# Expert stage: both transpositions of a tile placed next to each other in its middle

### Which function is being tuned?

```python
x = L0_attn_x                                  # (16, 512, 128) float32
x = _layernorm(x + _L0_attn_ref(x, ...))       # attention: q, k, v, softmax, projection
x = _layernorm(x + _L0_ffn_ref(x, ...))

def _L0_ffn_ref(x, ...):
    ...
    capacity = max(MIN_CAP, math.ceil(S / E * CAP_FACTOR))      # S = 8192 tokens, E = 8: 1024
    residual = x.reshape(S, M)
    attn_out = layer_norm(residual, attn_nw, attn_nb)
    combine, dispatch = top1_gate(attn_out, wg, capacity)
    dispatched = jnp.einsum('sec,sm->ecm', dispatch, attn_out)
    h = jax.nn.gelu(jnp.einsum('ecm,emi->eci', dispatched, inter_w) + inter_b[:, None, :], approximate=True)
    expert_out = jnp.einsum('eci,eim->ecm', h, output_w) + output_b[:, None, :]
    moe_out = jnp.einsum('sec,ecm->sm', combine, expert_out)
    rh = jax.nn.gelu(attn_out @ res_inter_w + res_inter_b, approximate=True)
    res_mlp_out = rh @ res_output_w + res_output_b
    coef = jax.nn.softmax(attn_out @ res_coef, axis=-1)
    out = res_mlp_out * coef[:, :1] + moe_out * coef[:, 1:]
    return (out + residual).reshape(Bx, Tx, M)
```

### What was edited?

On TensorE, `turn(t + 1)` goes from the start of step `t` to the point behind the second up and down groups, directly ahead of `back(t - 2)`. On ScalarE, `s_norm(t + 1)`, which reads what was turned, goes from the start of the step to directly ahead of `e_copy(t - 2)`. On VectorE, `s_split(t + 1)` goes from the start of the step to behind the second split of `h`. Nothing else changes.

```diff
--- before.py
+++ after.py
@@ -1080,8 +1080,6 @@
                 pe.wait_ge(r_kept, KEPT)
 
                 def step(t, e, k):
-                    if real(t + 1):
-                        turn(t + 1, (k + 1) % 4)
                     for c in range(IC):
                         if real(t):
                             up(t, e, k, c)
@@ -1090,6 +1088,8 @@
                             res_up(pe, EARLY, EARLY % 2, c)
                         if real(t - 1):
                             down(t - 1, e if k % 2 else e - 1, (k - 1) % 4, c)
+                        if c == 1 and real(t + 1):
+                            turn(t + 1, (k + 1) % 4)
                         if c == 1 and real(t - 2):
                             back(t - 2)
 
@@ -1142,8 +1142,6 @@
                 s_norm(0, 0)
 
                 def step(t, e, k):
-                    if real(t + 1):
-                        s_norm(t + 1, 1 - k % 2)
                     if isinstance(t, int) and t == NT - 1:
                         res_high(act, EARLY, EARLY % 2)
                         bias_in(act, EARLY, EARLY % 4)
@@ -1157,6 +1155,8 @@
                     if isinstance(t, int) and t == NT:
                         for c in range(2):
                             res_gelu(act, EARLY, EARLY % 2, c)
+                    if real(t + 1):
+                        s_norm(t + 1, 1 - k % 2)
                     if real(t - 2):
                         e_copy(t - 2, k % 2)
                     if real(t):
@@ -1226,13 +1226,13 @@
                 s_split(0, 0)
 
                 def step(t, e, k):
-                    if real(t + 1):
-                        s_split(t + 1, 1 - k % 2)
                     if isinstance(t, int) and NT - 1 <= t <= NT:
                         res_low(ve, EARLY + t - (NT - 1), (EARLY + t - (NT - 1)) % 2)
                     if real(t):
                         for c in range(IC):
                             h_split(t, k % 2, c)
+                            if c == 1 and real(t + 1):
+                                s_split(t + 1, 1 - k % 2)
                             if c == 1 and k % 2 == 0 and more(e + 1):
                                 prepare(e + 1, 1 - k // 2)
                             if c == 1 and k % 2 == 1 and more(e + 1):
```

### What does the profiler show before the change?

How to read it: one execution, slowest core, us unless ns; L and a number is a source line. 1 busy time by engine, 2 the same in 40 slices (tenths; PEclk the granted TensorE clock), 3 DMA queues, 4 the chain that set the end, 5 groups by cost and what they waited for, 6 DMA issues and landing times.

```text
span 407.0 us, 8067 instructions
## 1 busy us (share of the span) xinstructions
PE 391.4 (96%) x2279; PEld 314.0 (77%) x2279; DVE 329.6 (81%) x1157; ACT 310.5 (76%) x641; POOL 281.9 (69%) x292
## 2 busy tenths in 40 slices
PE   8999999999999999988999999999999999999991
PEld 7667777777677777756888888888877899999991
DVE  4858888878888888886439999999996468998994
ACT  4888687888887778878858888888877776877761
POOL 3255787888888878775730666666657739999993
PEclk9999999999999999999999999999999999999998
DMA  7771255552121111400034133343111043334312
GB/s 231 268 268 50 80 183 176 175 172 66 42 66 47 44 35 33 136 5 9 11 95 143 44 108 92 93 119 96 57 40 46 15 129 102 106 105 134 128 52 78
DMA packets 27086, 39.48 MB, mean 97 GB/s; under 512 B 4718, under 2 KB 10861, under 8 KB 27042
## 3 DMA queue, kind: packets, MB, share of 16 engines
q1 hardware_dynamic: 22512, 34.58, 26.6%
q0 software_dynamic: 4096, 4.08, 3.4%
q10 hardware_dynamic: 434, 0.31, 0.3%
HBM read 22.16 MB, written 21.23 MB: 107 GB/s over the span
## 4 chain that ended last, share of the span: by engine, by line
PE 72%; POOL 7%; issue 6%; ACT 6%; DVE 5%; DMA 2%; POOLq 0%; SPq 0%; DVEq 0%; ACTq 0%
PE bank L183 11%; PE bank L433 8%; POOL slots_dram L255 5%; PE bank L1064 4%; PE bank L1056 4%; PE bank L1066 4%; PE bank L1054 4%; PE bank L1055 4%; PE bank L1065 4%; PE bank L473 3%; PE bank L165 3%; PE bank L167 3%; PE bank L166 3%; PE bank L422 3%; ACT rows L602 2%
## 5 line engine op out<-in xcount | busy, mean ns | idle before, releaser
L1180 POOL DMA_INDIRECT moe_dram<-e_out,s_in x64 | 67.9, 1062 | 50.6 <-ACT e_out L1119 34.5
L255 POOL DMA_INDIRECT slots_dram<-rows,slot_all x64 | 63.2, 988 | 27.7 <-issue 15.5
L183 PEld LDWEIGHTS bank<-res_out,h 128*128 128x128 f32 x448 | 57.6, 191 | 4.4
L172 ACT ACTIVATE h<-bank,vecs 128x512 f32<-128x512 f32 x64 | 43.3, 684 | 21.4 <-PE bank L167 21.4
L433 PE MATMUL bank<-probT,x_in 128*128 128x512 f32 x128 | 57.9, 594 | 0.9 <-issue 0.8
L183 PE MATMUL bank<-res_out,h 128*128 128x128 f32 x448 | 58.2, 275 | 0.0
L596 ACT ACTIVATE prob<-bank,nmax 128x512 f32<-128x512 f32 x64 | 43.2, 686 | 18.0 <-DVE nmax L719 18.0
L1108 ACT ACTIVATE h<-bank,vecs 128x512 f32<-128x512 f32 x64 | 43.9, 689 | 10.4 <-PE bank L1056 7.5
L1378 POOL TENSOR_SCALAR res<-y,mean,rs 128x128 f32<-128x128 f32 x56 | 48.1, 869 | 2.4 <-issue 2.0
L1221 DVE TENSOR_TENSOR hL<-h,hH 128x512 fp32r<-128x512 f32 x64 | 45.9, 717 | 2.2
L622 ACT ACTIVATE probT<-bank 128x512 f32<-128x512 f32 x64 | 35.6, 593 | 11.0 <-PE bank L473 10.6
(11 more groups left out here) (187 smaller groups left out, 1024.0 us busy)
## 6 DMA issues: line engine op xcount, KB each, us to landing
slots_dram<-empty_t SPq DMA_DIRECT2D x4, 1056.0 KB, 8.7
s_in<-slots_dram SPq DMA_DIRECT2D x16, 264.0 KB, 2.8
xt_in<-x_T SPq DMA_DIRECT2D x16, 256.0 KB, 3.6
x_in<-x_tok SPq DMA_DIRECT2D x16, 256.0 KB, 2.8
moe_dram<-zero_t SPq DMA_DIRECT2D x4, 1024.0 KB
moe<-moe_dram SPq DMA_DIRECT2D x16, 256.0 KB, 2.8
out<-res SPq DMA_DIRECT2D x14, 256.0 KB, 2.0
wi_in<-inter_w SPq DMA_DIRECT2D x8, 256.0 KB, 3.2
```

Of the source, the lines that this page charges most:

```text
L172: act.activation(h2[:, u, c], psum[c][:], ACT.Gelu_apprx_tanh, bias=res_bias[:, c:c + 1])\
L183: mm = pe.matmul(R, h2[:, u, c, j * P:(j + 1) * P], res_out[:, c], start=False, stop=(c == IC - 1), skip_group_check=True)
L255: po.indirect_dma_start(out=slots_dram, out_offset=bass.IndirectOffsetOnAxis(ap=slot_all[:, b, j:j + 1], axis=0), in_=rows[:, b, j], in_of ...
L1180: po.indirect_dma_start(out=moe_dram, out_offset=bass.IndirectOffsetOnAxis(ap=s_in[:, t % RING, j, D:D + 1].bitcast(U32), axis=0), in_=e_o ...
```

### How fast was the old version?

| | |
|---|---|
| time, median of 3 runs | 408.49 us (408.38 to 408.94) |
| the profiled execution | 408.79 us, span 407.0 us |
| PE busy, whole span | 391.4 us (96%) |
| VectorE busy, whole span | 329.6 us (81%) |
| ScalarE busy, whole span | 310.5 us (76%) |
| 240 to 260 us of the span: PE, VectorE, ScalarE, GpSimd busy | 20.00, 19.48, 16.99, 13.14 us |
| the same stretch, granted TensorE clock | 1.00 |
| `hH` cast L1219 and `hL` subtraction L1221 (VectorE), mean | 452 ns, 717 ns |
| GELU L1108 (ScalarE), mean | 689 ns |

### What happened to the run time?

New time over old: 1.0166, so slower.

The changed kernel takes 416.21 us (median of 6 runs, 415.1 to 416.88), the kernel before 408.72 us in the same comparison: the two medians lie 7.5 us apart. The ratio estimated from all these runs is 1.0166, 95% interval 1.015 to 1.0182, by which the change costs 6.8 us (6.1 to 7.4 us). The spans of the six runs, 413.2 to 415.0 us with a median of 413.9 us, against 407.0 us before, fit the smaller figure. The profiled execution took 415.68 us.

What follows compares the result with a forecast made beforehand. The prediction took TensorE, never idle in the expert stage, as the bound: 408.49 us plus 4.0 us of bank waits plus a 1.9 us start stall gave 414.4 us; it predicted 414.3 us, range 412.3 to 415.9.

Steps and rivals of the forecast that it cites:

- The main cause: Expert stage, tiles 2 to 14: down matmuls wait until ScalarE empties the one-bank accumulator; 0.31 us each, 4.0 us in all.
- the single wait: Start of expert stage: TensorE ends the first tile near 214.45, second tile's operand split near 216.4; about 1.9 us stall.
- The term that was mis-sized: Gap before the first down group in tiles 2 to 14: next matmul 0.54 us later, not 0.23; 13 x 0.31 = 4.0 us.
- TensorE never idles: Expert stage before the change, about 211 to 318 us: TensorE always busy, about 6.41 us for a tile with both turns.
- Later tiles: Turned rows are split about 5.8 us into a 6.7 us tile, so VectorE's path should not bind again; no time added.
- Joining saves nothing: TensorE, middle of a tile: at equal pitch, joining the two groups of four transposes saves nothing, so only new waits count.
- The strongest way to another end: Eight transposes in a row run 0.4 us per tile shorter, 6 us over 15 tiles, about 408.4 us; faster 0.02, same 0.03.

### Why was the prediction right in its mechanism and short in size?

The forecast was 414.3 us (412.3 to 415.9), 5.8 us slower. Measured: 6.8 us slower by the ratio (1.0166; 6.1 to 7.4 us), 7.5 us by the two medians. The median of the six runs, 416.21 us, lies 0.3 us above the forecast's upper end.

**The main cause: one accumulator bank, and the filler between two tiles gone.** The forecast said that the down groups accumulate in one bank, that TensorE must not start the next tile's down group before ScalarE has emptied it, and that the input turn (0.36 us) plus one up group (0.7 us) fill this time. Without the turn 0.31 us would stay open in tiles 2 to 14. This was right: the trace of the changed kernel has 13 new gaps of 0.52 to 0.54 us where the pitch is 0.23 us. With only TensorE's turn back at the start of the step they vanished and the kernel took 411.17 us, 2.0 us over the kernel before. With the turn left in the middle and a second up group put ahead of the first down group they vanished too, at 410.80 us, 1.4 us over it. So it is the missing filler, whichever work it is; of the 6.6 us that the expert stage grew (from 109.25 to 115.87 us), these tiles are 4.7 us, and the other 1.9 us are the single wait below. The Trainium skill, page "PSUM — Partial Sum Buffer", section "Engine vs sequencer instructions", says that matmuls start and complete in program order, even where a weight load overlaps; the trace agrees: TensorE stood for 0.31 us in front of the down group at 250.60, although the second up group, written behind it, could have run there, as it did without a gap in the kernel with two up groups first.

**The term that was mis-sized.** The forecast put 0.31 us for each gap, 4.0 us for 13. The pitch of the tiles rose by 0.36 us (6.41 to 6.77 us), 4.7 us for 13. The matmul behind a wait takes 0.31 us to the next start in place of 0.23 us. This stands already in the trace of the kernel before, in a late step that had the gap; I had read only the gap ahead of it:

```profile
304.68 0.47 PE L1064 MATMUL bank<-hH,woH 128*128 128x512 f32 x1
...
304.99 0.40 PE L1065 MATMUL bank<-hH,woL 128*128 128x512 f32 x1
```

Gap and matmul behind it make 0.38 us; slightly quicker matmuls behind the joined transpositions gave 0.02 us of it back. The forecast also said that TensorE never idles in the stage before the change, while the last steps have such gaps, as the forecast itself used; this did not bear on the sum.

**The single wait: right in size, its reason too narrow.** The forecast was one wait of 1.9 us at the start, since the second tile's operand is now split on VectorE behind two splits of `h` of the first tile. The trace shows 1.77 us, and 0.11 us behind it. But with the first step alone put back as before the change, the kernel took 414.95 us, 5.9 us over the kernel before (5.1 to 6.7 us), and the stage grew by 6.0 us where this reason asks for 5 us: the wait was 1.53 us, at the start of the third tile. And with the new order only from step 8 on it was 0.31 us. It is a debt of VectorE, a lag behind TensorE that comes due when its split is put later. The first tile has no down groups; TensorE passes it in 3.2 us, while VectorE needs 5.9 us for a tile, so VectorE is furthest behind there. The casts of `s_f` of two tiles in a row, in the kernel before:

```profile
218.63 0.42 DVE L1212 CAST sH<-s_f 128x512 fp32r<-128x512 f32 x1
...
224.55 0.42 DVE L1212 CAST sH<-s_f 128x512 fp32r<-128x512 f32 x1
```

In the old order the next tile's operand goes ahead of two splits of `h`, 2.1 to 2.3 us of work, and comes in time in spite of the lag; in the new order it comes behind them, and TensorE pays the lag once, wherever the order is switched. Only part of the fall from 1.53 to 0.31 us comes from a smaller lag: the operand is ready 7.49 us after the first up group of the step begins (214.30 to 221.79) in the one kernel and 7.00 us (259.21 to 266.21) in the other, 0.5 us less. The other 0.7 us come from TensorE, which had 6.01 us of its own time in the early step and 6.75 us in the late one, as the late one has output transpositions and a bank wait.

**Later tiles are not bound by this path.** The forecast said that from the third tile on the operand is split early enough, and that VectorE gets room. Right. In a middle tile of the changed kernel VectorE ends the split of the next tile at 255.36 (254.67 + 0.69), and TensorE wants it at 256.40, 1.0 us later. VectorE even waits 0.5 us a tile for GELU. It becomes a limit only once the bank waits are gone: with two up groups ahead of the first down group VectorE let TensorE wait a little in five tiles.

**Joining saves nothing.** The forecast said that eight transpositions in a row take TensorE as long as two groups of four. Right at the place: 1.80 us in both orders. The matmuls further behind run slightly quicker: with the bank waits removed, the tiles without another wait took 6.35 us in place of 6.41 us. The strongest way to another end, 0.4 us a tile saved by the joining, did not come; it was also reckoned over 15 tiles, while only 13 steps have both turns, which would have made it 5.2 us and not 6.

**What stays open.** The stage's growth of 6.6 us and the time's of 6.8 us agree within the interval; whether the rest comes from the stages around it was not tried, and neither was why the two medians lie 7.5 us apart.

### What carries over to other kernels?

Before work is moved out of a place, ask what it hides there. Between the last write into an accumulator bank and its next use an engine needs other work at least as long as the emptying (here 1.22 us from the start of the last matmul, 249.38, to the start of the next one, 250.60). One up group fills 0.7 us of it; the four transpositions, which seemed free to move, filled the rest. The last tile of a loop, where such work is missing already, shows in the old trace what the change will do; read there the gap and the first instruction behind it. When an order is changed on an engine that lags, count one wait, as long as its lag exceeds what the waiting engine still has to do, and don't take it for a matter of the first iteration.

### What did the runs show of the hardware that was not expected?

A matmul whose weight load starts only just ahead of it takes 0.08 us more until the next one starts. Behind a wait, in the timeline of the changed kernel:

```profile
250.56 0.19 PEld L1064 LDWEIGHTS bank<-hH,woH 128*128 128x128 f32 x1 [0.54 <-issue]
250.67 0.19 PEld L1065 LDWEIGHTS bank<-hH,woL 128*128 128x128 f32 x1
```

The load starts at 250.56, 0.04 us ahead of its matmul at 250.60, and the next matmul follows 0.30 us later. For the matmul at 250.90 it started at 250.67, 0.23 us ahead. The same stands behind each group of transpositions, where nothing waits; in the kernel before:

```profile
259.16 0.19 PEld L1054 LDWEIGHTS bank<-sH,wiH 128*128 128x128 f32 x1
259.19 0.48 PE L1054 MATMUL bank<-sH,wiH 128*128 128x512 f32 x1
...
259.50 0.40 PE L1055 MATMUL bank<-sH,wiL 128*128 128x512 f32 x1
```

That the late load is the cause is argued from these rows and not shown. By them, fewer, longer waits are cheaper than many short ones.

VectorE's work for a tile is not a fixed time. The same cast of `s_f`, by the view of its line, of the kernel before and then of the changed one:

```profile
L1212 DVE CAST sH<-s_f x16: 420/576/581, 209.8 to 300.8; 128x512 fp32r<-128x512 f32 x16
```

```profile
L1212 DVE CAST sH<-s_f x16: 420/427/430, 210.0 to 308.3; 128x512 fp32r<-128x512 f32 x16
```

The columns are least, median and longest duration in ns. Before the change the median was 576 ns, after it 427 ns. In the kernel before, VectorE takes 5.92 us for a tile up to 224.55, while GpSimd issues nothing (its first scatter of the outputs starts at 225.71), then 6.16 to 6.25 us for the next three tiles and 6.37 to 6.44 us after that, with four scatters in each tile and without idle time. The lengthening goes with a scatter that is under way: of the 16 casts of `s_f` the 12 that begin 0.32 to 0.33 us before a scatter's end take 573 to 581 ns, the four without a scatter 420 to 427 ns. In the traces of the two kernels and of the five variants, 182 of 560 casts of `s_f` and `h` in the expert stage take over 500 ns, and every one of them began while a scatter was under way; not every cast that began so was lengthened. In the changed kernel no cast of `s_f` meets more than the last 0.05 us of a scatter. The Trainium skill, page "SBUF — State Buffer", section "SBUF: two separate sides", says that VectorE and GpSimd share one pair of ports by an exclusive lock, which whoever starts first holds for its whole instruction while the other is fully blocked; on VectorE's side it names instructions in a mode that uses both port pairs, or with two inputs in SBUF. The order of starts in the trace agrees with it: only casts that began behind a scatter under way take over 500 ns. The size does not: those 12 casts met 0.32 to 0.33 us of a scatter and took 0.16 us more, not 0.33 us. No run here took the scatters away, so the link is argued and not shown.
